# Scan set-up of a four-layer kernel: selection mask, time-step weights, softplus split, weight preparation placed elsewhere, tail in halves

## The chip, the cores and the metric

The kernel runs on one core of a Trainium2 chip. Its metric is the device time of one execution in microseconds. It was timed three times before the change; the median is 1274.26 us. One further execution was taken with the hardware profiler, and every duration below is from it.

## The reference

The reference is a decoder of four layers (the last two use other formulas), each an attention-like sublayer and a feed-forward sublayer, on x of 4 x 256 x 256. The change lies in the first sublayer, a selective scan, and in the preparations of the second and third. With `ctx` of 4 x 256 x 128 and LayerNorm(x) as gate input z, the first computes:

```
xz   = ctx @ in_proj_w.T                         # 1024 tokens x 256 channels
u    = silu(depthwise_conv4(xz) + conv_b)        # causal, within a batch
dt,B,C = split(u @ x_proj_w.T, [8, 16, 16])
dt   = softplus(dt @ dt_proj_w.T + dt_proj_b)
for each of 16 states n:   h_n[t] = exp(-exp(A_log)[n]*dt[t]) * h_n[t-1] + dt[t]*u[t]*B[t,n]
y    = (sum_n h_n * C[:,n] + D*u) * silu(z)
x    = x + tanh(g_xattn[0]) * y
```

The second sublayer is LayerNorm, a linear layer 256 x 256 in which activations, kernel and bias are rounded to 8-bit integers by their own scales, a relu, a second such rounding, and the gated addition to x. The third is an attention with 16 heads whose keys and values come from `ctx`.

## The kernel before, in words

Everything is written out by hand for five engines, with semaphores between them; each engine executes its instructions in the order of the program. The names of the functions end in the engine. `sublayer_end` (L121) is a barrier of four engines after each sublayer. All loads of the first sublayers are issued at the start by SyncE, in the order of `load_list` (L2470).

The channels (2 groups g of 128) lie on partitions, the 1024 tokens on the free axis. An f32 matmul shows as two records in the profile. The order of the first sublayer is:

1. GpSimd builds the constants (L217) and then `m_sel`, a 96 x 4096 mask of zeros and ones (L302 to L308), with a memset and three affine selects. It is used from L350 on.
2. VectorE computes the rotation angles of the last layer (L141), 32 elements in a row of short instructions; ScalarE takes their sines (L162) as its first work after the Tanh of the gains and then copies the in-projection out of PSUM (L388). VectorE then convolves (L437, L440), ScalarE applies Silu (L393).
3. TensorE computes B and C (L331), the 8-wide time step (L336), and from a copy of that (L403) the 256-wide time step (L342). Banks 4 to 7 of PSUM hold it.
4. VectorE splits B and C into three bf16 parts (L454 to L461) and computes softplus (L465 to L484) as max(v,0) + log1p(exp(-|v|)); exp and ln are ScalarE's (L409, L411), and a polynomial serves where exp(-|v|) is under 1/64. L486 gives dt*u. Then `m_ready` opens the scan.
5. The loop over 16 states: TensorE copies row n of B and of C to all partitions (L350). ScalarE makes the decay (L417) and copies C (L427). VectorE multiplies dt*u by B (L497) and scans (L503), GpSimd multiplies the scan's result by C (L319), and TensorE adds it up in PSUM (L358).
6. The tail: VectorE multiplies by silu(z) (L509), TensorE transposes (L378), VectorE adds to X (L514) and takes the statistics of the next LayerNorm (L171).

The second sublayer begins with a preparation on VectorE (L563 to L577): scales of the kernel and the bias, rounding, and copies out of PSUM of what TensorE transposed. TensorE then runs `rms_prepare_tensor`, which belongs to the third sublayer: 8 transposes of `ctx`, 16 of the value weights (L849), and 16 matmuls that multiply value and output weights per head, "the fold" (L852). ScalarE copies each of these seven steps out (L865). The rounded activations (L592 to L588), their transposes (L648), the matmuls (L656) and the second rounding (L600 on) follow.

Of the kernel before, what the change touches and what calls it, by code (L numbers as in the profile page):

```python
# [40 lines left out]
def build(nc, a, out):  # L41
    with ExitStack() as ctx:
# [217 lines left out]
        m_an = c0.take(G * NS, "p (g n) -> p g n", g=G)  # L260
        m_dd = c0.take(G * P, "p (g n) -> p g n", g=G)
        m_z = c0.take(G * TOK)

        m_v, m_abs, m_e, m_l = m_da, m_dbu, m_h, m_hc
        m_bcf, m_r1 = m_cv[:, 0, :], m_cv[:, 1, :]
        m_dtl = m_pad.rearrange("p g b l -> p (g b l)")[:, 0:TOK]
# [9 lines left out]
        m_bcf_ready = sem("m_bcf_ready")  # L276
        m_dtl_ready = sem("m_dtl_ready")
        m_dtproj = sem("m_dtproj")
        m_abs_ready = sem("m_abs_ready")
# [12 lines left out]
        hc_ready = sem("hc_ready")  # L292
        hc_free = sem("hc_free")
# [6 lines left out]
        def mamba_gpsimd(pool):  # L300

            nc.gpsimd.memset(m_sel[0:3 * 2 * NS, :], 0.0)  # L302
            pool.drain()
            v = m_sel[0:3 * 2 * NS, :].rearrange("k (r m) -> k r m", m=P)
            for j in range(3):
                nc.gpsimd.affine_select(out=v, in_=v, compare_op=ALU.not_equal, fill=1.0, base=-2 * NS * j,
                                        pattern=[[-1, 2 * NS], [0, P]], channel_multiplier=1)
                pool.drain()  # L308
            pool.drain().then_inc(m_sel_ready, 1)
            stats_gpsimd(pool, 0)  # L310
            pool.sem_inc(hc_ready, 2 * G)
            with pool.Fori(0, NS // 2) as i:
                for s in range(2):
                    n = 2 * i + s
                    pool.wait_ge(c_copied, n + 1)
                    for g in range(G):
                        pool.wait_ge(da_free, n * G + (G + g + 1))
                        pool.wait_ge(hc_free, n * G + (g + 1))
                        nc.gpsimd.tensor_tensor(m_hc[:, g, :], m_h2[s][:, g, :], m_cs[:, s, :], ALU.mult).then_inc(hc_ready, 1)  # L319

        def mamba_tensor(pe):
# [6 lines left out]
            pe.wait_ge(m_silu, 1)  # L328
# [5 lines left out]
            for n in range(HALF):  # L334
                for g in range(G):
                    last = nc.tensor.matmul(PS[0:R, HALF + n, :], w_dtl[:, g, :], m_u[:, g, n * BANK:(n + 1) * BANK],  # L336
                                            start=g == 0, stop=g == G - 1)
            last.then_inc(m_xproj, 1)
            pe.wait_ge(m_dtl_ready, 1)
            for g in range(G):  # L340
                for n in range(HALF):
                    last = nc.tensor.matmul(PS[:, 4 + HALF * g + n, :], w_dt[:, g * P:(g + 1) * P],  # L342
                                            m_dtl[0:R, n * BANK:(n + 1) * BANK], start=True, stop=True)
            last.then_inc(m_dtproj, 1)
            pe.sem_inc(hc_free, G)
            pe.wait_ge(m_abs_ready, 1)
# [7 lines left out]
            def accumulate(n):  # L354
                for g in range(G):
                    pe.wait_ge(hc_ready, n * G + (2 * G + g + 1))
# [6 lines left out]
            rows(NS, 2, c_ready)  # L363
            for g in range(G):
# [9 lines left out]
            accumulate(NS - 1)  # L374
            pe.wait_ge(m_gated, 1)
            for t in range(NT):
                for g in range(G):
                    last = nc.tensor.transpose(PS[:, t // 2, (t % 2) * D + g * P:(t % 2) * D + (g + 1) * P],  # L378
                                               m_y[:, g, t * P:(t + 1) * P], ident[:, :])
            last.then_inc(m_turned, 1)  # L380

        def mamba_scalar(act):
            tables(act, "silu")
            angles_scalar(act)
            for g in range(G):
# [4 lines left out]
                last.then_inc(m_padded, 1)  # L390
            for g in range(G):
                act.wait_ge(m_conved, g + 1)
                nc.scalar.activation(m_u[:, g, :], m_cv[:, g, :], ACT.Silu, bias=m_cols[:, g, KW:KW + 1])  # L393
            act.drain().then_inc(m_silu, 1)
            act.wait_ge(stats_ready, 1)
            with act.Fori(0, NT) as t:
                normalise(t, 0, ACT.Silu, m_z[:, bass.ds(t * D, D)])
            act.drain().then_inc(m_z_ready, 1)
            arrived(act, "m1")
            tables(act, "exp")  # L400
            nc.scalar.activation(m_an[:, :, :], w_al[:, :, :], ACT.Exp).then_inc(m_an_exp, 1)
            act.wait_ge(m_xproj, 2)
            nc.scalar.activation(m_dtl[0:R, :], PS[0:R, HALF:2 * HALF, :].rearrange("p a b -> p (a b)"),  # L403
                                 ACT.Copy).then_inc(m_dtl_ready, 1)
            nc.scalar.activation(m_bcf[0:96, :], PS[0:96, 0:HALF, :].rearrange("p a b -> p (a b)"),
                                 ACT.Copy).then_inc(m_bcf_ready, 1)

            act.wait_ge(m_abs_ready, 1)
            nc.scalar.activation(m_e[:, :, :], m_abs[:, :, :], ACT.Exp, scale=-1.0).then_inc(m_exp_ready, 1)  # L409
            act.wait_ge(m_u1_ready, 1)  # L410
            nc.scalar.activation(m_l[:, :, :], m_abs[:, :, :], ACT.Ln).then_inc(m_ln_ready, 1)  # L411
            act.wait_ge(m_ready, 1)
# [8 lines left out]
            with act.Fori(0, NS // 2) as i:  # L421
                for s in range(2):
# [5 lines left out]
                                         ACT.Copy).then_inc(c_copied, 1)  # L428

        def mamba_vector(dve):  # L430
            nc.vector.memset(m_pad[:, :, :, 0:KW - 1].rearrange("p g b l -> p (g b) l"), 0.0)
            angles_vector(dve)
            arrived(dve, "m0")
            for g in range(G):
# [7 lines left out]
                last.then_inc(m_conved, 1)  # L442
            arrived(dve, "x")
            with dve.Fori(0, NT) as t:
                tile_stats(t)
            stats_vector(dve, 0)
            dve.wait_ge(m_an_exp, 1)
            nc.vector.tensor_scalar(m_an[:, :, :], m_an[:, :, :], -1.0, None, ALU.mult)
            dve.wait_ge(consts_ready, 1)
            for g in range(G):  # L450
                nc.vector.tensor_scalar(m_dd[:, g, :], ident[:, :], m_cols[:, g, KW + 2:KW + 3], None, ALU.mult)

            dve.wait_ge(m_bcf_ready, 1)
            nc.vector.tensor_copy(m_split[0:96, :], m_bcf[0:96, :])  # L454
            dve.drain()
            nc.vector.tensor_tensor(m_r1[0:96, :], m_bcf[0:96, :], m_split[0:96, :], ALU.subtract)
            dve.drain()
            nc.vector.tensor_copy(m_mid[0:96, :], m_r1[0:96, :])
            dve.drain()
            nc.vector.tensor_copy(m_split[32:64, :], m_mid[32:64, :])  # L460
            nc.vector.tensor_tensor(m_split[64:96, :], m_r1[64:96, :], m_mid[64:96, :], ALU.subtract)  # L461

            dve.wait_ge(m_dtproj, 1)
# [2147 lines left out]
```

## Time and profile before

| | us |
|---|---|
| median of three runs | 1274.26 (1274.0 to 1275.72) |
| the profiled execution, its own time | 1274.3 |
| its span | 1272.4 |
| VectorE busy | 871.4 (68%) |
| TensorE matmuls busy | 1016.4 (80%) |
| ScalarE busy | 617.8 (49%) |
| GpSimd busy | 291.0 (23%) |

The span is the time between the first and the last recorded instruction. Times in rows are counted from the span's start. The busy shares are means over very different stages, so a stage is read by itself. In this profile the first sublayer ends at 237.8 us and the second at 284.4 us. An engine's busy share doesn't say whether it sets the end; the chain of waits does.

### The profile page before, as it was taken

What the parts mean: (1) busy time and instruction counts of PE and PEld (TensorE: products, weight loads), DVE (VectorE), ACT (ScalarE), POOL (GpSimd) and SP (SyncE); (2) the same over time, 40 slices, a digit from 0 to 9 for tenths busy, and PEclk for the clock granted to TensorE, in tenths of its full rate; (3) what the DMA queues carried; (4) which work ended last, traced back from release to release, by engine and by line L of the source; (5) the groups of instructions that cost most, each with busy time, mean ns of one, the idle gap of its engine ahead of it and who ended that gap; (6) DMA issues with size and microseconds to landing.
All of it is one profiled execution on the core that took longest, in us unless ns stands there. A gap on an engine that the chain in (4) does not pass through costs nothing.

```text
span 1272.4 us, 17855 instructions
## 1 busy us (share of the span) xinstructions
PE 1016.4 (80%) x5568; PEld 695.3 (55%) x5576; DVE 871.4 (68%) x1586; ACT 617.8 (49%) x1463; POOL 291.0 (23%) x223
## 2 busy tenths in 40 slices
PE   2727676427999999999889699887888888799596
PEld 0202222424888888888745566555555555567264
DVE  7599997674888888787623377776776667767411
ACT  2323332215565566566431276665666656577421
POOL 5037777001111111111100342232031231210000
PEclk7667878667999999999989989988988798999799
DMA  8400000400000000000010000000000000000000
GB/s 269 99 0 0 0 0 0 167 1 1 1 2 1 1 1 1 2 1 1 13 54 1 0 1 1 1 1 1 1 1 2 1 2 1 2 1 2 1 1 33
DMA packets 21714, 21.18 MB, mean 17 GB/s; under 512 B 7608, under 2 KB 17792, under 8 KB 21632
## 3 DMA queue, kind: packets, MB, share of 16 engines
q1 hardware_dynamic: 21632, 20.16, 5.1%
q8 instruction: 43, 0.70, 0.2%
q14 instruction: 39, 0.32, 0.1%
HBM read 19.10 MB, written 1.05 MB: 16 GB/s over the span
## 4 chain that ended last, share of the span: by engine, by line
PE 57%; DVE 17%; DVEq 8%; ACT 6%; issue 6%; POOL 3%; ACTq 2%; POOLq 2%
PE PS L1809 6%; PE PS L1819 5%; PE PS L943 4%; PE PS L923 3%; PE PS L1300 3%; PE PS L953 3%; PE PS L905 3%; PE PS L358 3%; PE PS L1833 3%; PE PS L962 2%; PE PS L2455 2%; PE PS L2462 2%; DVEq L494 2%; POOL WORK L319 2%; PE PS L933 2%
## 5 line engine op out<-in xcount | busy, mean ns | idle before, releaser
L2206 DVE TENSOR_REDUCE WORK<-PS 128x2 f32<-128x512 f32 (+1 forms) x192 | 129.1, 674 | 69.7 <-PE PS L1809 69.2
L2017 ACT ACTIVATE WORK<-PS,WORK 128x256 f32<-128x256 f32 (+1 forms) x384 | 156.6, 477 | 8.4 <-DVE WORK L2206 8.2
L1819 PE MATMUL PS<-ident,WORK 128*128 128x128 f32 x768 | 118.4, 294 | 7.5 <-DVE ARENA L2274 3.6
L319 POOL TENSOR_TENSOR WORK<-WORK 128x1024 f32<-128x1024 f32 x32 | 103.7, 3259 | 82.3 <-DVE WORK L503 82.3
L358 PE MATMUL PS<-WORK,ident 128*128 128x512 f32 x128 | 85.1, 817 | 45.5 <-POOL WORK L319 45.5
L1809 PE MATMUL PS<-WORK 32*128 32x256 f32 (+1 forms) x768 | 112.9, 419 | 5.9 <-ACT WORK L1992 2.9
L1819 PEld LDWEIGHTS PS<-ident,WORK 128*128 128x128 f32 x768 | 89.9, 149 | 44.3 <-issue 38.6
L897 POOL TENSOR_TENSOR WORK<-WORK 128x256 f32<-128x256 f32 x64 | 45.7, 715 | 286.0 <-ACT WORK L1012 285.4
L503 DVE TENSOR_TENSOR_SCAN WORK<-WORK 128x1024 f32<-128x1024 f32 x32 | 92.9, 2943 | 4.4 <-issue 4.4
L1809 PEld LDWEIGHTS PS<-WORK 32*128 32x128 f32 x768 | 68.4, 195 | 41.9 <-issue 23.8
L2025 ACT ACTIVATE WORK<-PS 128x512 f32<-128x512 f32 x96 | 57.4, 598 | 60.8 <-PE PS L1819 60.5
L417 ACT ACTIVATE WORK<-WORK 128x1020 f32<-128x1020 f32 x32 | 36.6, 1147 | 99.7 <-DVE WORK L503 81.3
L358 PEld LDWEIGHTS PS<-WORK,ident 128*128 128x128 f32 x128 | 31.1, 261 | 93.9 <-POOL WORK L319 65.5
L1025 ACT ACTIVATE WORK<-PS,WORK 128x256 f32<-128x256 f32 x128 | 70.4, 554 | 10.0 <-DVE WORK L1103 10.0
L953 PE MATMUL PS<-ARENA,WORK 128*128 128x256 f32 x256 | 70.9, 399 | 0.5 <-ACT WORK L1034 0.5
L2214 DVE COPY WORK<-PS 128x512 f32<-128x512 f32 x96 | 65.7, 684 | 5.0 <-PE PS L1819 5.0
L943 PE MATMUL PS<-WORK 128*128 128x256 f32 x256 | 66.7, 383 | 2.8 <-DVE WORK L1109 2.8
L905 PE MATMUL PS<-XT,ARENA 128*128 128x256 f32 x256 | 66.5, 384 | 0.6 <-ACT WORK L1018 0.6
L923 PE MATMUL PS<-WORK 128*128 128x256 f32 x256 | 65.6, 379 | 0.0
L192 POOL TENSOR_TENSOR rstd<-st,mhalf 128x8 f32<-128x8 f32 x6 | 9.9, 1643 | 230.0 <-DVE st L182 230.0
L943 PEld LDWEIGHTS PS<-WORK 128*128 128x128 f32 x256 | 47.1, 191 | 23.5 <-issue 13.5
L1099 DVE TENSOR_REDUCE WORK<-PS 128x2 f32<-128x512 f32 x64 | 44.1, 689 | 22.1 <-PE PS L923 21.4
(316 smaller groups left out, 2082.9 us busy)
## 6 DMA issues: line engine op xcount, KB each, us to landing
ARENA<-in_L_qkv SPq DMA_DIRECT2D x1, 4096.0 KB, 16.6
ARENA<-in_L_wo SPq DMA_DIRECT2D x1, 2048.0 KB, 22.1
ARENA<-in_L_w SPq DMA_DIRECT2D x2, 1024.0 KB, 6.4
X<-in_x SPq DMA_DIRECT2D x1, 1024.0 KB, 6.5
WORK<-in_L_gate SPq DMA_DIRECT2D x1, 1024.0 KB, 5.3
WORK<-in_L_up SPq DMA_DIRECT2D x1, 1024.0 KB, 7.9
WORK<-in_L_down SPq DMA_DIRECT2D x1, 1024.0 KB, 10.1
out<-X SPq DMA_DIRECT2D x1, 1024.0 KB, 5.0
```

Source lines behind the costliest of these rows:

```text
L319: nc.gpsimd.tensor_tensor(m_hc[:, g, :], m_h2[s][:, g, :], m_cs[:, s, :], ALU.mult).then_inc(hc_ready, 1)
L358: last = nc.tensor.matmul(PS[:, 4 + HALF * g + k, :], ident[:, :], m_hc[:, g, k * BANK:(k + 1) * BANK], start=False, stop=False, skip_grou ...
L503: nc.vector.tensor_tensor_scan(m_h2[s][:, g, :], m_da[:, g, :], m_dbu[:, g, :], 0.0, ALU.mult, ALU.add).then_inc(da_free, 1)
L905: last = nc.tensor.matmul(PS[:, query_bank(n), 0:S], w_qkv[:, h, k * P:(k + 1) * P], XT[:, k, b * S:(b + 1) * S], start=k == 0, stop=k == 1)
L923: last = nc.tensor.matmul(PS[:, n % 2, l * S:(l + 1) * S], r_q[:, n % 3, l * P:(l + 1) * P], r_knt[:, n // GH % 3, n % GH, :], start=True, ...
L943: last = nc.tensor.matmul(PS[:, 3, 0:S], r_ctx[:, LT * b + k, :], r_pt[:, n % 2, k, :], start=k == 0, stop=k == LT - 1)
L953: last = nc.tensor.matmul(PS[:, 4, l * D:(l + 1) * D], r_ut[:, n % 2, l * P:(l + 1) * P], w_om[:, h, :], start=h == 0 and l == 0, stop=h = ...
L1025: nc.scalar.activation(r_p[:, n % 2, l, :], PS[:, n % 2, l * S:(l + 1) * S], ACT.Exp, bias=r_nb[:, n % 4, l:l + 1], scale=r_rq[:, n % 4, l ...
L1809: last = nc.tensor.matmul(PS[:, n % AHEAD, l * S:l * S + L.keys], qt[rows, c % 2, g, l * P:(l + 1) * P], km[rows, c % 2, g, j, 0:L.keys], ...
L1819: last = nc.tensor.transpose(bank(("turn", n))[:, k * S + l * P:k * S + (l + 1) * P], pr[:, n % AHEAD, l, k * P:(k + 1) * P], ident[:, :])
L2017: last = nc.scalar.activation(pr[:, n % AHEAD, l, 0:keys], PS[:, n % AHEAD, l * S:l * S + keys], ACT.Exp, bias=nm[:, n % AHEAD, l:l + 1])
L2206: nc.vector.tensor_reduce(nm[:, n % AHEAD, :], PS[:, n % AHEAD, :].rearrange("p (l k) -> p l k", l=LT)[:, :, 0:where(n)[0].keys], AX.X, AL ...
```

## The change

It touches sublayers one to three up to the start of the third. What each engine does changes as follows.

- The mask: VectorE adds three slices of the identity into `m_rows`, and one ScalarE copy spreads it to `m_sel`. GpSimd's memset and selects are gone. ScalarE's first table load is that of Silu; sines and Tanh come after the copies of the in-projection.
- The time step: TensorE transposes the 8-wide weights, multiplies them with the other factor into one 256 x 256 weight `m_wdt`, and computes the time step straight from u, group by group as Silu delivers it, ahead of B and C.
- Softplus: abs (with the bias) and max(v,0) are taken by ScalarE from PSUM (Abs, Relu), exp per group; ScalarE also takes the bf16 copies of the split. VectorE keeps the polynomial and the additions.
- Silu(z) moves on ScalarE from before the scan to behind its last copy of C, with a table load.
- The second sublayer's weight preparation moves into the scan's set-up: scales on VectorE behind the convolution, rounding on GpSimd, transposes on TensorE, copies on VectorE. The third sublayer's 16 transposes and the fold move there too, ahead of the first rows of B; the transposes of `ctx` move to the end of the second sublayer.
- The last state is multiplied by C on VectorE instead of GpSimd. The tail works by channel group and by half of the tokens. `Fori` loops over tiles are written out.
- Two buffers of the fourth sublayer change their place in memory.

```diff
         def mamba_gpsimd(pool):
-            nc.gpsimd.memset(m_sel[0:3 * 2 * NS, :], 0.0)
-            for j in range(3):
-                nc.gpsimd.affine_select(out=v, in_=v, ...)
+            fq_weights_gpsimd(pool)
             stats_gpsimd(pool, 0)
...
         def mamba_tensor(pe):
+            pe.wait_ge(m_padded, G)
+            for g in range(G):
+                last = nc.tensor.transpose(PS[0:R, 2, g * P:(g + 1) * P], w_dtl[:, g, :], ident[:, :])
+            last.then_inc(m_dtlt_ps, 1)
+            pe.wait_ge(m_dtlt_ready, 1)
+            for g in range(G):
+                last = nc.tensor.matmul(PS[:, 3, g * D:(g + 1) * D], m_dtlt[0:R, g * P:(g + 1) * P], w_dt[:, :],
+                                        start=True, stop=True)
+            last.then_inc(m_wdt_ps, 1)
+            pe.wait_ge(m_wdt_ready, 1)
+            for k in range(G):
+                pe.wait_ge(m_silu, k + 1)
+                for g in range(G):
+                    for n in range(HALF):
+                        last = nc.tensor.matmul(PS[:, 4 + HALF * g + n, :], m_wdt[:, k, g * P:(g + 1) * P],
+                                                m_u[:, k, n * BANK:(n + 1) * BANK], start=k == 0, stop=k == G - 1)
+                    if k == G - 1:
+                        last.then_inc(m_dtproj, 1)
             ... (B and C as before; the 8-wide product and L342 are gone)
+            fq_weights_tensor(pe)
+            rms_turn_tensor(pe)        # waits for the loads and m_pos_ready, 16 transposes
+            rms_fold_tensor(pe)        # waits for f_w_ready, 16 matmuls in 4 steps
             pe.sem_inc(hc_free, G)
-            pe.wait_ge(m_abs_ready, 1)
+            pe.wait_ge(m_split_ready, 1)
...
             rows(0, 0, b_ready)
+            pe.wait_ge(r_prep_sb, PREP)
             rows(NS, 2, c_ready)
...
         def mamba_scalar(act):
+            nc.scalar.activation(m_sel..., m_rows[0:96, :].unsqueeze(2).broadcast_to(...), ACT.Copy)
             ... (copies of the in-projection, of m_dtlt and m_wdt, sines, Tanh, Silu per group)
+            for g in range(G):
+                act.wait_ge(m_dtproj, g + 1)
+                nc.scalar.activation(m_abs[:, g, :], step_inputs(g), ACT.Abs, bias=m_cols[:, g, KW + 1:KW + 2])
+                act.drain()
+                nc.scalar.activation(m_e[:, g, :], m_abs[:, g, :], ACT.Exp, scale=-1.0).then_inc(m_exp_ready, 1)
             act.wait_ge(m_u1_ready, 1)
             nc.scalar.activation(m_l[:, :, :], m_abs[:, :, :], ACT.Ln).then_inc(m_ln_ready, 1)
+            act.wait_ge(m_xproj, 1)
+            nc.scalar.activation(m_split[0:96, :], PS[0:96, 0:HALF, :]..., ACT.Copy).then_inc(m_high, 1)
+            for g in range(G):
+                last = nc.scalar.activation(m_pos[:, g, :], step_inputs(g), ACT.Relu, bias=...)
+            last.then_inc(m_pos_ready, 1)
+            rms_prepare_scalar(act, 0, 2)
+            act.wait_ge(m_rest, 1)     # two copies of 32 x 1024, then .then_inc(m_mids, 1)
+            rms_prepare_scalar(act, 2, PREP)
             act.wait_ge(m_ready, 1)
...
         def mamba_vector(dve):         # order behind the convolution
+            fq_scales_vector(dve)
             ... (statistics of x; stats_vector; m_dd; waits for m_exp_ready 2; the polynomial)
+            nc.vector.tensor_tensor(m_r1[0:96, :], PS[0:96, 0:HALF, :]..., m_split[0:96, :], ALU.subtract)
+            fq_turned_vector(dve)
             ... (the two instructions of m_e)
+            dve.wait_ge(m_mids, 1)
+            nc.vector.tensor_tensor(m_split[64:96, :], m_r1[64:96, :], m_mid[64:96, :], ALU.subtract)
+            nc.vector.tensor_tensor(flat(m_dt), flat(m_pos), flat(m_e), ALU.add)
...
+            for g in range(G):         # the last state
+                states(NS - 1, 1, g)
+                dve.wait_ge(hc_free, (NS - 1) * G + (g + 1))
+                nc.vector.tensor_tensor(m_hc[:, g, :], m_h2[1][:, g, :], m_cs[:, 1, :], ALU.mult).then_inc(hc_last, 1)
...
+        def fq_weights_gpsimd(pool):
+            pool.wait_ge(f_s_ready, 1)
+            for j in range(2):         # three tensor_scalar of 128 x 256 each
+                integer_weights(f_kqt[:, j, :], w_k0[:, j, :], f_s[:, 6 + j:7 + j], f_tmp[:, j, :])
+                last = nc.gpsimd.tensor_scalar(f_skm[:, j, :], ones[:, :], f_s[:, 3 + j:4 + j], None, ALU.mult)
+            pool.drain().then_inc(f_kq_ready, 1)
+            integer_weights(f_bq[:, :], w_b0[:, :], f_s[:, 8:9], f_tmp[:, 0, :])
+            nc.gpsimd.tensor_scalar(f_bq[:, :], f_bq[:, :], f_s[:, 5:6], None, ALU.mult).then_inc(f_bq_ready, 1)
```

## Rows read from the trace of the kernel before

**Rows 1.** Windows view, by stage: engines' busy us (count), granted TensorE clock, DMA.
```profile
43.00:55.00 12.00, 7.06 (x10) 2.19 (x9) 9.00 (x8) 1.01 (x2) 0.00 (x0) 0.50 0.24 23
112.00:225.00 113.00, 77.44 (x152) 29.01 (x149) 98.74 (x48) 37.03 (x35) 81.79 (x26) 0.80 0.00 0
```

**Rows 2.** Timeline of the start: start us, us, engine, line, work [idle before].
```profile
6.06 3.83 POOL L306 TENSOR_SCALAR_AFFINE_SELECT WORK<-WORK 96x4096 bf16<-96x4096 bf16 x1 [0.19 <-issue]
6.25 3.68 DVE L150 TENSOR_SCALAR a_turns<-a_turns 128x32 f32<-128x32 f32 x1
7.36 6.10 PE L325 MATMUL PS<-w_ctxT,w_in 128*128 128x512 f32 x8 [7.36 <-DMA w_m_cols<-in_L_cols]
19.00 2.07 ACT L388 ACTIVATE WORK<-PS 128x512 f32<-128x512 f32 x4
20.20 0.76 DVE L437 TENSOR_SCALAR WORK<-WORK,w_m_cols 128x1024 f32<-128x1024 f32 x1 [1.71 <-ACT WORK L388]
25.80 4.00 DVE L440 SCALAR_TENSOR_TENSOR WORK<-WORK,w_m_cols 128x1024 f32<-128x1024 f32 x3
```

**Rows 3.** The same view, set-up of the scan.
```profile
42.66 6.93 PE L342 MATMUL PS<-WORK,w_dt 8*128 8x512 f32 x8 [1.86 <-ACT WORK L403]
54.51 1.91 ACT L409 ACTIVATE WORK<-WORK 128x2048 f32<-128x2048 f32 x1 [10.99 <-DVE WORK L468]
56.45 1.23 DVE L471 TENSOR_SCALAR WORK<-WORK 128x2048 f32<-128x2048 f32 x1 [1.98 <-ACT WORK L409]
58.89 7.03 DVE L476 SCALAR_TENSOR_TENSOR WORK<-WORK 128x2048 f32<-128x2048 f32 x3
77.93 2.18 ACT L417 ACTIVATE WORK<-WORK 128x1020 f32<-128x1020 f32 x2 [18.31 <-DVEq L489]
```

**Rows 4.** Groups by line and shape: count, busy us, mean ns, idle before.
```profile
L393 ACT ACTIVATE WORK<-WORK,w_m_cols 128x1024 f32<-128x1024 f32 x2 | 2.3, 1150 | 7.6 <-DVE WORK L440 7.6
L202 ACT ACT_TABLE_LOAD x2 | 2.6, 1283 | 0.1
L897 POOL TENSOR_TENSOR WORK<-WORK 128x256 f32<-128x256 f32 x64 | 45.7, 715 | 286.0 <-ACT WORK L1012 285.4 <-PE PS L912 0.7
L1380 POOL COPY w_m_rep<-w_ctxT 128x128 f32<-128x128 f32 x4 | 1.0, 295 | 0.1
```

**Rows 5.** Timeline of the last states of the scan.
```profile
210.47 1.98 PE L358 MATMUL PS<-WORK,ident 128*128 128x512 f32 x4 [1.70 <-POOL WORK L319]
211.05 6.00 DVE L503 TENSOR_TENSOR_SCAN WORK<-WORK 128x1024 f32<-128x1024 f32 x2 [0.27 <-issue]
215.03 6.46 POOL L319 TENSOR_TENSOR WORK<-WORK 128x1024 f32<-128x1024 f32 x2 [2.31 <-DVE WORK L503]
219.24 5.99 PE L358 MATMUL PS<-WORK,ident 128*128 128x512 f32 x8 [4.48 <-POOL WORK L319]
```

**Rows 6.** The same view, the tail of the first sublayer.
```profile
225.26 2.36 DVE L509 TENSOR_TENSOR WORK<-PS,WORK 128x1024 f32<-128x1024 f32 x2 [8.21 <-PE PS L358]
227.70 3.41 PE L378 MATMUL PS<-ident,WORK 128*128 128x128 f32 x16 [2.48 <-DVEq L512]
231.15 2.35 DVE L514 SCALAR_TENSOR_TENSOR X<-PS,tg,X 128x2048 f32<-128x2048 f32 x1 [3.53 <-PE PS L378]
233.87 3.88 DVE L171 BATCH_NORM_STATS2 bn<-X  x8 [0.37 <-issue]
```

**Rows 7.** The same view, the second sublayer.
```profile
241.22 2.08 ACT L196 ACTIVATE WORK<-X,nmr,rstd  x4 [30.77 <-DVE nmr L187]
247.69 1.22 DVE L592 TENSOR_REDUCE WORK<-WORK 128x4 f32<-128x1024 f32 x1
251.45 7.07 PE L852 MATMUL PS<-ARENA,WORK 128*128 128x256 f32 x32
261.71 1.66 DVE L600 SCALAR_TENSOR_TENSOR WORK<-PS,WORK 128x256 f32<-128x256 f32 x4 [4.31 <-PE PS L656]
271.68 1.41 DVE L171 BATCH_NORM_STATS2 bn<-X 128x6 f32<-128x256 f32 x4
```

More of the change, by code:

```diff
@@ L402, in mamba_scalar @@
[L402 to L409, printed above, removed]
+                nc.scalar.activation(m_u[:, g, :], m_cv[:, g, :], ACT.Silu, bias=m_cols[:, g, KW:KW + 1]).then_inc(m_silu, 1)
@@ L410, in mamba_scalar @@
             act.wait_ge(m_u1_ready, 1)
             nc.scalar.activation(m_l[:, :, :], m_abs[:, :, :], ACT.Ln).then_inc(m_ln_ready, 1)
+            act.wait_ge(m_xproj, 1)
+            nc.scalar.activation(m_split[0:96, :], PS[0:96, 0:HALF, :].rearrange("p a b -> p (a b)"),
+                                 ACT.Copy).then_inc(m_high, 1)
+            for g in range(G):
+                last = nc.scalar.activation(m_pos[:, g, :], step_inputs(g), ACT.Relu, bias=m_cols[:, g, KW + 1:KW + 2])
+            last.then_inc(m_pos_ready, 1)
@@ L428, in mamba_scalar @@
                                          ACT.Copy).then_inc(c_copied, 1)
+            tables(act, "silu")
+            act.wait_ge(stats_ready, 1)
+            for t in range(NT):
+                last = normalise(t, 0, ACT.Silu, m_z[:, t * D:(t + 1) * D])
+            last.then_inc(m_z_ready, 1)
         def mamba_vector(dve):
+            dve.wait_ge(consts_ready, 1)
+            nc.vector.tensor_tensor(m_rows[:, :], ident[:, 0:2 * NS], ident[:, 2 * NS:4 * NS], ALU.add)
+            dve.drain()
+            nc.vector.tensor_tensor(m_rows[:, :], m_rows[:, :], ident[:, 4 * NS:6 * NS], ALU.add).then_inc(m_rows_ready, 1)
             nc.vector.memset(m_pad[:, :, :, 0:KW - 1].rearrange("p g b l -> p (g b) l"), 0.0)
@@ new lines, in fq_weights_tensor @@
+        def fq_weights_tensor(pe):
+            pe.wait_ge(f_kq_ready, 1)
+            for k in range(2):
+                for j in range(2):
+                    nc.tensor.transpose(PSB[:, 2, k * D + j * P:k * D + (j + 1) * P], f_kqt[:, j, k * P:(k + 1) * P],
+                                        ident_b[:, :])
+            for j in range(2):
+                last = nc.tensor.matmul(PS[:, 3, j * P:(j + 1) * P], f_skm[:, j, :], ident[:, :], start=True, stop=True)
+            last.then_inc(f_w_turned, 1)
@@ new lines, in rms_fold_tensor @@
+        def rms_fold_tensor(pe):
+            pe.wait_ge(f_w_ready, 1)
+            for i in range(2, PREP):
+                pe.wait_ge(r_prep_sb, 2 if i == 2 else i - 2)
+                b = prep_bank(i)
+                out = PS[:, b:b + 2, :].rearrange("p a b -> p (a b)")
+                for j in range(4):
+                    h = 4 * (i - 2) + j
+                    last = nc.tensor.matmul(out[:, j * D:(j + 1) * D], r_wvt[:, h, :], w_om[:, h, :], start=True, stop=True)
+                last.then_inc(r_prep_ps, 1)
@@ L2495, in _ @@
         def _(act):
-            arrived(act, "gains")
-            nc.scalar.activation(tg[:, :], tg[:, :], ACT.Tanh).then_inc(gains_ready, 1)
+            tables(act, "silu")
             mamba_scalar(act)
```

305 lines of the change are left out of this document (151 added, 154 removed).

## The prediction

> **What bounds the kernel now.** I read the stages in windows first. From 43 to 55 us the engines take turns: VectorE is busy 9.00 us of 12, ScalarE 1.01, and TensorE works 7.06 at a granted clock of 0.50, its lower level of 1.2 GHz [rows 1]. Before the first decay ScalarE waits 18.31 us for VectorE, which goes through softplus alone [rows 3]. In the scan, 112 to 225 us, VectorE is busy 98.74 and GpSimd 81.79 of 113 us [rows 1]. Then I read the timeline. At the start a 32-element VectorE instruction takes 3.68 us while a 3.83 us select of GpSimd runs beside it [rows 2]; the sines and so the copies of the in-projection (19.00 us) come behind this, although the matmuls were done at 13.5. The convolution runs from 20.20 to 29.8. The time step passes two matmul stages and a copy, ends at 49.6, and the first decay starts at 77.93 [rows 3]. In the scan the first of two scans ends only at 215.03, where GpSimd's product can start, and that product ends only after the second scan [rows 5]: 6.00 us for two scans, 6.46 for two products, and a period of 8.8 us. They exclude each other. The change leaves this period alone, so all its effect lies before 77.93 and after 211.
>
> **The set-up, step by step, in the profiled execution's own clock.** GpSimd's selects go. The angles are then nine short instructions behind a load at 4.3 us, done about 7 us. ScalarE spreads the mask: 2048 elements take 1.91 us [rows 3], so 4096 take 3.8, from 2.9 to 6.8 us, beside the loads. In-projection as before, 7.36 to 13.5 [rows 2]; its second product is out by 10.8, and with a copy of 0.6 us the convolution of group 0 can start at 11.5. Two groups take 9.6 us (20.20 to 29.8), so it ends at 21.1 instead of 29.8.
>
> ScalarE: last in-projection copy 14.1; the two transposes 0.7, copy 0.4, two matmuls with 256 columns at the lower clock 1.7 (half of L342's 0.87 us per record of 512 columns, four records), copy 0.6: 17.7. Sines and Tanh 0.6, Silu of group 0 1.15 [rows 4]: 19.5. That is 3 us later than the convolution alone would allow, and it costs nothing, as group 1 decides. Tanh had a table load of its own before; whether it shares Silu's set no row shows. Bounds: nothing, or two loads of 1.28 us [rows 4], of which the wait for group 1 would hide most; I take nothing.
>
> TensorE: the first half of the time step is four matmuls, eight records, from cold, 6.1 us like L325 [rows 2]: 19.5 to 25.8, and u of group 1 is there at 22.3. The second half at the higher clock takes 3.5 us (the four records in 1.98 [rows 5], twice, less their fixed part): 29.3. Abs and exp of group 0 fit in between; group 1's abs (1.1) and exp (1.15) end at 32.1. At the lower clock throughout it would be 33.2 + 2.5 = 35.8.
>
> VectorE has the convolution until 21.1, scales 1.8 (reductions of 512 and 256 elements, 0.9 by the 1.22 for 1024 [rows 7], and short ones), statistics of x 3.1 (twice 1.41 [rows 7], and a start), then stats_vector, which waits for GpSimd's power, which now stands behind twelve weight instructions. No row has a GpSimd tensor_scalar of 128 x 256. From below: a copy of half the width takes 0.295 us; from above: a two-input product of this width 0.715 [rows 4]. I take 0.5, nearest to twice the copy less its fixed part; with drains 6.3 us from 22.9, then the power, about 1.7 with its wait, nmr and m_dd 0.7, and 1 us of mutual blocking: 32.8. So GpSimd's branch and the exp branch end together, 32.8 and 32.1. Bounds of the first: 30 (0.3 us each) and 38.9 (rival B).
>
> From 32.8 VectorE's queue is the path until m_ready: two tensor_scalar of 1.22 us [rows 3], seven two-input instructions of 2048 elements that remain (three and one of the polynomial, two on m_e, the addition of m_pos) and dt*u, eight at 2.29 = 18.3; two subtractions of 1024 elements at 1.2 (half of 2.29 and a start), two copies of together 0.8, 0.3 for small ones, drains 0.8. Sum 2.4 + 18.3 + 2.4 + 0.8 + 0.3 + 0.8 = 25.0; m_ready at 57.8, first decay at 58.0. What VectorE loses from its queue is v, abs and three of the copies of the split, with their waits; its polynomial stays.
>
> Beside it ScalarE: Ln until 36, high part 37, Relu 39.2. TensorE: B and C until 32.8, f_kq work until 34.5, then waits for Relu, as its banks are needed. The 16 transposes run from 39.3, cold at first, until about 45. The fold waits for f_w_ready (VectorE, 46.7) and takes 7.07 us at the higher clock [rows 7]: 53.8. The rows of B are out at 54.8, before 58.0. So fold and weights cost nothing while TensorE keeps its clock. At the lower clock (14.1 us) the fold ends at 60.8, and rows of B at 61.7: 3.7 us lost. ScalarE's last fold copy, queued ahead of the first decay, would go the same way. Set-up: 77.9 - 58.0 = 19.9 us gained; bounds 10 (GpSimd's branch late by 6.1, and a cold fold's 3.7 on top, since f_w_ready shifts with it) and 22 (exp out at 31 and the short end of GpSimd's branch).
>
> **The tail**, in times of before. The first scan of the last state ends at 215.0, VectorE's product takes 1.3 (half of 2.29 and a drain), the second scan 2.1 (from 215.03 to 217.05 before [rows 5]), its product 1.3: 219.8. Before, GpSimd ended at 221.5 and TensorE's sums at 225.2, which had fallen to the lower clock (5.99 us at 219.24 against 1.98 for four records [rows 5]). Now sums of group 0 run beside the second scan, those of group 1 from 219.9: 221.9 warm (1.98 [rows 5]), 223.4 cold. Gating of group 1 1.2 us: 223.2. Transposes at 0.21 us [rows 6]: the first half is complete at 224.5. X addition 1.2 [rows 6], four statistics 1.41 [rows 7], twice, with drains: 230.2 against 237.8 [rows 6]. That is 7.6 us warm; cold sums and transposes make it 3.5. I take 6.5, since pauses of 1.7 us left the clock high [rows 5]. Silu(z), a table load of 1.28 [rows 4] and eight tiles at twice 2.08 [rows 7], from 210.5, is ready at 216: nothing.
>
> **The second sublayer.** VectorE's first reduction at 247.69 [rows 7] waited for its own weight work; the first half of the normalised x is there at 243.4 (241.22 + 2.08). So the rounding starts 4.2 us earlier and ends at 253.3. Before, TensorE was then held by the fold until 258.4. Now transposes 0.6 to 1.1, matmuls 0.9 to 1.7: L600 at 255.6 instead of 261.71, 6.1 us (5.6 to 6.6). The transposes of ctx and their copy are hidden behind 22 us of VectorE work.
>
> **Sum.** 19.9 + 6.5 + 6.1 = 32.5 us; 1274.3 - 32.5 = 1241.8. The profiled execution's 1274.3 equals the median of runs within 0.1, and the 1.9 us around the span (1274.3 - 1272.4) stay. I predict 1242.
>
> **A rule of the skill.** The trace shows one case of blocking of VectorE by GpSimd [rows 2] and scans against products [rows 5]. The Trainium skill, "SBUF — State Buffer", section on the two sides of ports, says a VectorE instruction with two SBUF inputs and a GpSimd one that reads SBUF lock each other out for a whole instruction. By that rule the moved rounding speaks against itself: GpSimd's twelve instructions and the st instructions would be serialised. By the rule each of six short VectorE instructions waits for one of 0.5 us: 3 us instead of the 1 us above, and 1244 instead of 1242, as all of it lies ahead of the power. The trace agrees as far as it goes: the L150 case has one SBUF input and waited all the same.
>
> **Rivals.** A: TensorE is cold in set-up and tail. For it: 43 to 55 us ran at 0.50 after a pause of 1.86 us [rows 1, 3]; against it: the four records after a pause of 1.70 us in 1.98 [rows 5]. For the tail: 5.99 us for eight records at 219.24 [rows 5]. It gives 19.9 - 3.7 = 16.2, tail 3.5, second sublayer 5.6: 25.3, 1249. Chance 0.22. B: GpSimd's weight work holds stats_vector. Twelve instructions at 0.715 us and drains take 9.3, six blocked ones 4.3, and 2.4 follows: 22.9 + 16.0 = 38.9 instead of 32.8, 6.1 us lost, 1248. For it: the product's 0.715 us [rows 4]; against: these are one-input instructions. Chance 0.15. C, the other sign: GpSimd's tensor_scalar with a scalar per partition is slow as such. VectorE and the whole path wait for it. Each of the twelve costs the path 12 times its excess; all of the gain is gone once one takes 0.5 + (32.5 / 12) = 3.2 us. The highest comparable row, a select of 3.83 us, has 4096 elements [rows 2]; at 3.8 us each the path loses 39.6, 1281. Against it: 0.715 for a product. Chance 0.03. D: the change doesn't do what it says: the fold moved into the set-up merely exchanges places, on the path there because f_w_ready stands behind the polynomial in VectorE's queue; then 7.1 of the gain returns, 1249. It is against the 4 us of room worked out above; chance 0.08.
>
> **How the numbers follow.** Forecast 0.50 (1238 to 1246), A 0.22, B 0.15, D 0.08, C 0.03, and 0.02 that losses together leave no change. The bounds of the parts add to 36.2 us (1238) and 19.1 (1255), which takes in A, B and D; below I put 2 us more for the scan's period, which the change leaves alone but which stands fifteen times. Range 1236 to 1255. A difference under 0.2%, 2.5 us, can't be told from none. Faster 0.95, same 0.02, slower 0.03.
>
> **What would show it.** The chain of angle instructions ends near 7 us and the convolution at 21; first decay at 58; the fold about 7 us long and ended before 58 (14 us: A); the wait of nmr for GpSimd ends near 32 (B, if 36 or more); GpSimd's tensor_scalar at 0.5 us; the last X statistics 230.2 - 19.9 = 210; the scan period 8.8 us. A shift of the period by 0.2 us would move the result by 3 us, and a lower clock in the later sublayers would make the sum wrong without any of these steps failing.

## The result and the profile after

The changed kernel takes 1243.18 us (median of four runs, 1242.91 to 1244.73) against 1274.13 before; the ratio is 0.9766, 95% interval 0.9738 to 0.9795. Forecast were 1242 us and a range of 1236 to 1255. The profiled execution after took 1244.73 us with a span of 1243.0, so it is 1.5 us above its median. Runs of the kernel before scatter more than its first three showed: in two later sessions eleven each lay between 1261.6 and 1278.0, and their medians on the three chips of the experiments were 1270.83, 1269.88 and 1269.59. Against these the changed kernel gains 27.6 and 25.9 us, in the two sessions that had both, and not the 31 of the first comparison.

Cut at the same events in both profiled executions (first decay; first scan of the last state; end of the statistics of the first and of the second sublayer), the spans differ as follows.

| stretch | before, us | after, us | gained | forecast |
|---|---|---|---|---|
| start to first decay | 77.93 | 60.34 | 17.6 | 19.9 |
| to the last state's first scan | 133.1 | 133.0 | 0.2 | 0 |
| tail | 26.7 | 18.3 | 8.4 | 6.5 |
| second sublayer | 46.6 | 40.8 | 5.8 | 6.1 |
| the rest | 988.0 | 990.6 | -2.6 | 0 |

The timeline of the kernel after, set-up of the scan (columns as in [rows 2]):

```profile
2.78 3.62 ACT L407 ACTIVATE WORK<-w_m_rows 96x4096 bf16<-96x4096 f32 x1 [0.69 <-DVE w_m_rows L477]
4.93 0.18 DVE L150 TENSOR_SCALAR a_turns<-a_turns 128x32 f32<-128x32 f32 x1
...
11.35 0.75 DVE L484 TENSOR_SCALAR WORK<-WORK,w_m_cols 128x1024 f32<-128x1024 f32 x1 [4.64 <-ACT WORK L413]
...
18.46 8.92 PE L350 MATMUL PS<-WORK 128*128 128x512 f32 x16 [2.36 <-ACT WORK L425]
...
22.79 0.48 POOL L629 TENSOR_SCALAR WORK<-w_k,w_f_s 128x256 f32<-128x256 f32 x1 [20.59 <-DVEq L620]
23.43 1.08 POOL L631 TENSOR_SCALAR WORK<-WORK 128x256 f32<-128x256 f32 x1 [0.16 <-issue]
24.67 0.86 POOL L633 TENSOR_SCALAR WORK<-WORK 128x256 bf16<-128x256 f32 x1 [0.16 <-issue]
...
29.02 1.06 ACT L435 ACTIVATE WORK<-WORK 128x1024 f32<-128x1024 f32 x1
...
33.55 1.67 POOL L192 TENSOR_TENSOR rstd<-st,mhalf 128x8 f32<-128x8 f32 x1
...
35.25 0.17 DVE L187 SCALAR_TENSOR_TENSOR nmr<-st,rstd 128x8 f32<-128x8 f32 x1 [7.96 <-POOL rstd L192]
35.33 0.48 DVE L496 TENSOR_SCALAR WORK<-ident,w_m_cols 128x128 f32<-128x128 f32 x2
35.72 1.22 DVE L499 TENSOR_SCALAR WORK<-WORK 128x2048 f32<-128x2048 f32 x1
...
49.39 8.86 PE L924 MATMUL PS<-ARENA,WORK 128*128 128x256 f32 x32 [3.80 <-DVE w_f_sk L625]
...
58.28 1.02 ACT L932 ACTIVATE ARENA<-PS 128x1024 f32<-128x1024 f32 x1 [0.70 <-PE PS L924]
...
60.34 2.18 ACT L455 ACTIVATE WORK<-WORK 128x1020 f32<-128x1020 f32 x2 [1.03 <-DVEq L526]
```

What to see: the angle instruction that took 3.68 us beside a select [rows 2] takes 0.18 us without one, and the convolution starts at 11.35 instead of 20.20. The last exp ends at 30.1 us, but VectorE waits 7.96 us for GpSimd's power (`rstd`, the inverse root of the variance), which stands behind twelve weight instructions, and starts the polynomial at 35.72. From there to the first decay it is 24.6 us. The fold ends at 58.25 and ScalarE's last copy at 59.3, one microsecond ahead of the decay. The lines are cuts of a longer view; `...` marks what is left out.

The tail after, the same view, answering to [rows 5, 6]:

```profile
193.30 3.94 DVE L539 TENSOR_TENSOR_SCAN WORK<-WORK 128x1024 f32<-128x1024 f32 x1 [0.22 <-issue]
...
197.33 1.23 DVE L556 TENSOR_TENSOR WORK<-WORK 128x1024 f32<-128x1024 f32 x1
198.48 2.29 DVE L539 TENSOR_TENSOR_SCAN WORK<-WORK 128x1024 f32<-128x1024 f32 x1
198.62 1.98 PE L378 MATMUL PS<-WORK,ident 128*128 128x512 f32 x4 [0.42 <-DVE WORK L556]
...
202.13 1.98 PE L378 MATMUL PS<-WORK,ident 128*128 128x512 f32 x4 [1.54 <-DVE WORK L556]
203.96 1.04 PE L400 MATMUL PS<-ident,WORK 128*128 128x128 f32 x8
204.16 1.23 DVE L561 TENSOR_TENSOR WORK<-PS,WORK 128x1024 f32<-128x1024 f32 x1 [0.94 <-PE PS L378]
...
210.16 1.41 DVE L171 BATCH_NORM_STATS2 bn<-X 128x6 f32<-128x256 f32 x4
```

What to see: the last sums take 1.98 us for four records each, where the eight took 5.99 before [rows 5]; eight transposes take 1.04 us where sixteen took 3.41 [rows 6]. In the second sublayer the first reduction is no longer behind weight work, and the scaling of the matmul's result (L600 before, L679 after) starts 18.2 us after the statistics (before: 24.0, [rows 7]):

```profile
217.24 1.22 DVE L671 TENSOR_REDUCE WORK<-WORK 128x4 f32<-128x1024 f32 x1 [2.59 <-ACTq L702]
...
229.75 1.66 DVE L679 SCALAR_TENSOR_TENSOR WORK<-PS,WORK,w_f_sk 128x256 f32<-128x256 f32 x4 [2.83 <-PE PS L725]
```

### The profile page after: what moved, and what is told of

Its sections match the earlier page's. It is cut to its first block, busy times and chain, and to the rows that moved or that the text cites. A ratio compares the mean times of both kernels' runs of the same rounds, so it can differ in the third digit from the quotient of the medians.

```text
span 1243.0 us, 17750 instructions
## 1 busy us (share of the span) xinstructions
PE 1007.4 (81%) x5582; PEld 693.6 (56%) x5582; DVE 853.3 (69%) x1573; ACT 626.9 (50%) x1472; POOL 278.8 (22%) x229
## 4 chain that ended last, share of the span: by engine, by line
PE 54%; DVE 17%; DVEq 13%; issue 6%; ACT 5%; ACTq 2%; POOL 1%; POOLq 1%
DVEq L529 7%; PE PS L1888 6%; PE PS L1898 6%; PE PS L1021 4%; PE PS L1001 4%; PE PS L1379 4%; PE PS L1031 3%; PE PS L983 3%; PE PS L1912 3%; PE PS L2534 2%; PE PS L1040 2%; PE PS L2541 2%; PE PS L1011 2%; PE PS L1386 2%; DVE WORK L532 2%
## 5 line engine op out<-in xcount | busy, mean ns | idle before, releaser
L378 PE MATMUL PS<-WORK,ident 128*128 128x512 f32 x128 | 75.8, 737 | 51.9 <-POOL WORK L322 50.0
L322 POOL TENSOR_TENSOR WORK<-WORK 128x1024 f32<-128x1024 f32 x30 | 97.2, 3260 | 62.7 <-DVE WORK L539 62.7
L975 POOL TENSOR_TENSOR WORK<-WORK 128x256 f32<-128x256 f32 x64 | 45.6, 713 | 286.7 <-ACT WORK L1091 285.9
L378 PEld LDWEIGHTS PS<-WORK,ident 128*128 128x128 f32 x128 | 27.8, 233 | 94.9 <-POOL WORK L322 68.1
```

## The experiments

All are edits of the changed kernel. Times are medians of five or six runs; the ratio is to the kernel before, on the same chip. "Decay" is the start of the first decay in the trace. Runs sent together shared a chip: the first four, the next four, the last four.

### The changed kernel again

> The changed kernel itself, beside the variants below on one chip. Both theories: 1243 us, first decay at 60.3 us, period of the scan 8.8 us, second sublayer ending near 252 us. Its stretch from there to the end took 990.6 us against 988.0 before, in one profile each; if that is noise, it comes out between 987 and 992 here.

1243.22 us, ratio 0.9786 (0.9764 to 0.9807); decay 60.45. The rest took 989.0 us. Nothing before the second sublayer's end had moved by more than 0.2 us, so 1.6 of the 2.6 us that the rest lost in the first comparison are scatter of one kernel. A third execution of it, below, had a rest of 985.4 us, less than the 988.0 of the one trace of before: no loss in the rest is shown.

### Statistics first

```diff
-            fq_weights_gpsimd(pool)
             stats_gpsimd(pool, 0)
+            fq_weights_gpsimd(pool)
...
-            fq_scales_vector(dve)
             ... (statistics of x)
-            stats_vector(dve, 0)
+            stats_vector(dve, 0, lambda: fq_scales_vector(dve))
```

> Statistics of x and GpSimd's power ahead of the second sublayer's weight work; same instructions otherwise. Theory: in the changed kernel VectorE stands from 27.3 to 35.25 us behind GpSimd's twelve weight instructions, while exp was ready at 30.1. So the polynomial starts at 30 to 31 instead of 35.7, the first decay comes at 55 to 56 instead of 60.3, and the run at 1238 to 1239. Rival 1, mutual blocking: the weight instructions now lie beside the polynomial and take it back, 1241 or more. Rival 2: the fold (ended at 58.3) or the exp branch was the limit anyway, 1243.

1239.30 us, ratio 0.9756 (0.9736 to 0.9776), 3.9 us under the changed kernel beside it. The polynomial started at 28.50, 7.3 us earlier, but the decay at 57.45, only 3.0 earlier. Its timeline:

```profile
28.50 1.35 DVE L498 TENSOR_SCALAR WORK<-WORK 128x2048 f32<-128x2048 f32 x1 [1.25 <-ACT WORK L435]
...
31.26 7.17 DVE L503 SCALAR_TENSOR_TENSOR WORK<-WORK 128x2048 f32<-128x2048 f32 x3
...
34.06 2.91 POOL L630 TENSOR_SCALAR WORK<-WORK 128x256 f32<-128x256 f32 x1 [0.16 <-issue]
...
43.02 0.42 DVE L623 COPY w_f_kq<-PS 128x512 bf16<-128x512 bf16 x1 [1.06 <-PE PS L650]
...
47.60 8.76 PE L923 MATMUL PS<-ARENA,WORK 128*128 128x256 f32 x32 [1.21 <-ACT WORK L931]
...
49.64 1.22 DVE L515 TENSOR_TENSOR WORK<-WORK 32x1024 bf16<-32x1024 f32 x1 [1.18 <-ACT WORK L448]
...
55.65 0.07 DVE L523 MEMSET WORK<- 128x8 f32 x1
...
56.40 1.02 ACT L931 ACTIVATE ARENA<-PS 128x1024 f32<-128x1024 f32 x1 [0.70 <-PE PS L923]
...
57.45 2.18 ACT L455 ACTIVATE WORK<-WORK 128x1020 f32<-128x1020 f32 x2
```

What to see: beside the polynomial a GpSimd instruction of 1.08 us takes 2.91, while VectorE's three take 7.17 against 7.02 alone: here GpSimd pays. Its kernel weights are ready at 41.3 instead of 29.5, TensorE's queue (weights, value transposes, fold) slides behind them, and the decay follows ScalarE's last fold copy without idle time. The theory on the wait was right, the whole time near the forecast, but 4.3 of 7.3 us were taken back, a mixture of both rivals. VectorE's queue from the polynomial to its last instruction took 27.2 us instead of 24.3: it waits 1.06 us for the transposed weights and 1.18 for ScalarE's copies of the split, which stand behind the late value copies, and its instructions beside GpSimd's lose some 0.6. ScalarE's last fold copy, late as well, adds 1.4.

The rule cited in the prediction (the Trainium skill, "SBUF — State Buffer", section "SBUF: two separate sides") says that whichever of the two engines starts first holds the shared port pair for its whole instruction, while the other waits. The trace agrees for GpSimd: its instruction of 34.06 ends at 36.97, 0.93 us after the VectorE instruction that was running when it began. It doesn't agree for VectorE: the next one, from 36.11, took 2.33 us against 2.29 alone although GpSimd's ran beside it until 36.97. So the cost came down on the other engine than I had weighed.

### GpSimd's weight work made longer

```diff
             nc.gpsimd.tensor_scalar(f_bq[:, :], f_bq[:, :], f_s[:, 5:6], None, ALU.mult).then_inc(f_bq_ready, 1)
+            for _ in range(4):
+                pool.drain()
+                nc.gpsimd.tensor_scalar(f_tmp[:, 0, :], f_tmp[:, 0, :], MAGIC, Q8, ALU.subtract, ALU.min)
```

> Four more GpSimd instructions like the 1.08 us one, on a buffer no one reads any more, behind the weight work and ahead of the power. Theory that GpSimd's branch sets the start of the polynomial: each costs the path its 1.08 us and a drain, 5.0 us in all: 1248. Rival, that exp or the fold sets it: under 1 us.

1247.56 us, ratio 0.9817 (0.9793 to 0.9841); decay 65.33, 4.9 us later. The polynomial starts at 40.72 instead of 35.8. The first decay moves one for one with GpSimd's queue: this branch sets the start of the polynomial in the changed kernel.

### The fold back in the second sublayer

```diff
-            rms_turn_tensor(pe)        # in mamba_tensor, with their copies on ScalarE
-            rms_fold_tensor(pe)
...
         def fq_tensor(pe, u):
+            rms_turn_tensor(pe)
+            rms_fold_tensor(pe)
```

> The third sublayer's 16 transposes and the fold are back in the second sublayer, behind its start; the second sublayer's own weights stay in the set-up. Theory: they had room in the set-up, so the first decay stays within 1 us of 60.3; in the second sublayer the fold is in front of the transposes of the activations again, with seven copies less one on ScalarE, and costs 3 us there: 1246. Rival D of the prediction, that the fold is on the path in the set-up: the first decay comes 3 us or more earlier and the sum is 1243 or less.

1247.17 us, ratio 0.9818 (0.9797 to 0.9839). Decay 60.45, as in the control; the second sublayer 45.5 instead of 40.8 us. So the fold had room in the set-up although it ran 8.86 us; rival D falls. Its move is worth 4.7 us, more than the 3 I expected: in this run the fold took 9.11 us in the second sublayer, from 222.15, and the transposes of the activations stood behind it.

### Value transposes ahead of the weight transposes

Statistics first, and in `mamba_tensor`:

```diff
-            fq_weights_tensor(pe)
             rms_turn_tensor(pe)
+            fq_weights_tensor(pe)
             rms_fold_tensor(pe)
```

> Statistics first, as in the run before, and on TensorE the 16 transposes of the value weights ahead of the second sublayer's weight transposes instead of behind them. In that run the polynomial had started 7.2 us earlier (28.5 us), but the first decay only 2.9 us (57.45), behind ScalarE's last fold copy, as the fold started at 47.6 behind the weights that GpSimd delivered at 41.3. Theory: the fold now starts near 44, ends near 53, the first decay comes at 55 and the run at 1237. Rival: GpSimd's late weights (41 us) and VectorE's copies behind them hold the fold all the same, and it stays at 1239.

1235.07 us, ratio 0.9733 (0.9693 to 0.9772). This is the fastest version here, 8 us under the changed kernel by medians of different chips. Decay 55.73, with 0.84 us of waiting for VectorE: the queue of VectorE sets the end again, not the fold. The trace gives 4.7 us against the changed kernel up to the decay; the rest of the 8 lies in the later sublayers, of which below.

### All preparation back

Weights, transposes and fold are all at the start of the second sublayer, in the order of before.

> The whole preparation of the next sublayers (weights of the second, transposes and fold of the third) is back at the start of the second sublayer, in its order of before; mask, time step, softplus and tail stay as changed. Theory: the set-up then starts its polynomial when exp is ready, near 30 instead of 35.7, and the first decay comes near 54.5; the second sublayer takes 46.6 us again instead of 40.9. The two cancel: 1243, so that in the order as changed the moves brought nothing. Rival, the prediction's own account, in which the move costs the set-up nothing to 3 us and gives 6.1: 1246 to 1249.

1242.88 us, ratio 0.9785 (0.9747 to 0.9824). Decay 54.90 (polynomial from 30.51); second sublayer 46.2 us.

```profile
30.51 1.23 DVE L491 TENSOR_SCALAR WORK<-WORK 128x2048 f32<-128x2048 f32 x1 [3.66 <-ACT WORK L430]
...
54.90 2.18 ACT L448 ACTIVATE WORK<-WORK 128x1020 f32<-128x1020 f32 x2 [8.85 <-DVEq L517]
```

What to see: VectorE now waits for exp (3.66 us), not for GpSimd. The moves gained 5.4 us in the second sublayer and lost 5.5 in the set-up: in the order of the change they brought nothing, and in the order of the run before they bring nearly all of it (decay at 55.73, 0.8 us later than here). The rival, the prediction's own account in which the moved preparation costs the set-up 0 to 3 us, falls: it cost 5.4.

### The mask on GpSimd

```diff
+            (memset and three affine_select of m_sel, as before, ahead of fq_weights_gpsimd)
...
-            nc.scalar.activation(m_sel..., m_rows..., ACT.Copy)
```

> The mask is built by GpSimd's memset and three selects again, and ScalarE's copy is gone; all else as changed, the sines stay behind the in-projection's copies. Theory: VectorE's angles are held by the selects until 18.3 us as before, the convolution starts at 18.5 instead of 11.35, and everything up to the first decay comes 7 us later: 1250. Rival: the wait of VectorE for GpSimd later (8 us) swallows part of it, under 4 us; that can only be if the weight work were not itself behind the convolution, which it is.

1248.27 us, ratio 0.9830 (0.9788 to 0.9871). The convolution starts at 18.68 instead of 11.35, the polynomial at 43.06, the decay at 67.68, 7.3 us later than in the first trace after. The mask's term is 7.3 us on the path.

```profile
18.68 0.75 DVE L485 TENSOR_SCALAR WORK<-WORK,w_m_cols 128x1024 f32<-128x1024 f32 x1 [0.20 <-issue]
...
67.68 2.18 ACT L459 ACTIVATE WORK<-WORK 128x1020 f32<-128x1020 f32 x2 [0.47 <-DVEq L527]
```

### The last product on GpSimd, twice

```diff
             weighted(NS - 2, 0)
+            weighted(NS - 1, 1)
...
-            accumulate(NS - 1, hc_last)
+            accumulate(NS - 1)
```

> The last state's product with C is GpSimd's again, the halves of the tail stay. Theory: its first product is held by the second scan and the second follows at 6.46 us for both, so TensorE's last sums start 1.7 to 2 us later and, after a pause of 4.5 us, at the lower clock: the tail gets 2 to 4 us longer, 1245 to 1247. Rival: the halves alone give the tail's gain, under 1 us.

1239.43 us, ratio 0.9762 (0.9722 to 0.9802). In the trace the tail was longer, as forecast: 21.2 us against 18.3. The whole was 4 us shorter than the changed kernel's, which no theory had. The stretch behind the second sublayer took 983.7 us against 990.6 and 989.0. So I repeated both on one chip:

> The changed kernel again, beside the next one on the same chip. The kernel with the last product on GpSimd ran at 1239.4 us although its tail ended 2.9 us later; it won 5 us behind the second sublayer, in stretches that no kernel here changes (983.7 us against 989.0 of the changed kernel). Theory A, the kernel itself settles into another alignment there: the changed kernel stays at 1242 to 1244 on this chip too, and the next one at 1239. Theory B, the chip of that session: both come out within 1.5 us of 1243 and 1246, in their order by the tail.

> The last state's product on GpSimd, unchanged from the earlier run. The tail in the trace: 2.9 us longer again (statistics of x ended 21.2 us after the last state's first scan began, against 18.3). Theory A: 1239 in the whole; theory B: 1246.

1243.66 us (six runs from 1239.67 to 1244.54), ratio 0.9802 (0.9761 to 0.9843), and 1240.78 (1239.99 to 1243.33), ratio 0.9778 (0.9737 to 0.9819). The tail of the second was 22.4 us this time. The medians lie in the order of theory A, 2.9 us apart instead of 3 to 5, but in single executions each kernel takes both values: the profiled one of the changed kernel was its 1239.67, with a rest of 985.4 us, and that of the other its 1243.33, with 985.5. The power of GpSimd marks the start of some later sublayers: below, of the fourth, of the pipelined layers behind it, and of a stage near the end. These are those of the control of the first session, of this one, and of the first run with the last product on GpSimd:

```profile
602.22 1.64 POOL L192 TENSOR_TENSOR rstd<-st,mhalf 128x8 f32<-128x8 f32 x1 [15.29 <-DVE st L182]
683.54 1.64 POOL L192 TENSOR_TENSOR rstd<-st,mhalf 128x8 f32<-128x8 f32 x1 [75.13 <-DVE st L182]
1157.95 1.66 POOL L192 TENSOR_TENSOR rstd<-st,mhalf 128x8 f32<-128x8 f32 x1 [62.44 <-DVE st L182]
```

```profile
603.36 1.64 POOL L192 TENSOR_TENSOR rstd<-st,mhalf 128x8 f32<-128x8 f32 x1 [15.29 <-DVE st L182]
682.64 1.64 POOL L192 TENSOR_TENSOR rstd<-st,mhalf 128x8 f32<-128x8 f32 x1 [73.16 <-DVE st L182]
1155.39 1.66 POOL L192 TENSOR_TENSOR rstd<-st,mhalf 128x8 f32<-128x8 f32 x1 [60.96 <-DVE st L182]
```

```profile
605.30 1.64 POOL L192 TENSOR_TENSOR rstd<-st,mhalf 128x8 f32<-128x8 f32 x1 [15.28 <-DVE st L182]
684.49 1.64 POOL L192 TENSOR_TENSOR rstd<-st,mhalf 128x8 f32<-128x8 f32 x1 [73.04 <-DVE st L182]
1155.08 1.66 POOL L192 TENSOR_TENSOR rstd<-st,mhalf 128x8 f32<-128x8 f32 x1 [60.96 <-DVE st L182]
```

What to see: the fourth sublayer, a feed-forward (first to second power), took 81.3 us in one execution and 79.3 and 79.2 in the others; the pipelined layers behind it (second to third) took 474.4, 472.8 and 470.6. No instruction of theirs was changed. The windows view of the fourth sublayer for the same three executions (length; TensorE's busy time and records; granted clock; DMA share and GB/s) shows what differs:

```profile
602.22:683.54 81.32, 74.17 (x252) 0.92 0.08 26
603.36:682.64 79.28, 71.44 (x244) 0.96 0.07 26
605.30:684.49 79.19, 71.44 (x244) 0.96 0.08 26
```

The shorter stretches have the higher granted clock, and TensorE is busy 2.7 us less, for eight records fewer in the window. The fastest version, with the value transposes first, has 79.3 us at 0.96 as well; the first trace after and all preparation back have 81.5 and 81.6 at 0.92. Over the whole stretch behind the second sublayer TensorE worked 871.1 and 872.7 us in the two slower executions of the changed kernel and 865.4 in its faster one, for 5232 records each. So the scatter lies in TensorE's own time, and in the fourth sublayer it goes with the granted clock; why the clock was granted differently was not isolated. A difference of a few microseconds between whole times of such variants is no proof of a step; the trace's stretches are.

### The tail in one piece

```diff
+            pe.wait_ge(m_gated, G)
             for g in range(G):
-                pe.wait_ge(m_gated, g + 1)
...
-            for h in range(2):         # addition to X and statistics by halves
+            (one addition of 2048 elements, eight statistics)
```

> Last product on VectorE as changed, but the transposes wait for both groups, and the addition to x and the statistics are done whole, as before. Theory: the transposes of group 0 (1.0 us) fall behind the gating, the first statistics wait for all of the addition; the tail gets 2 to 3 us longer in the trace (from 18.3 to about 21). Rival: halves bring nothing since VectorE is busy throughout, under 0.5 us. The whole time follows the trace only within the few us that the later sublayers scatter.

1244.80 us, ratio 0.9807 (0.9766 to 0.9848). The tail took 19.3 us (193.27 to 212.54) against 18.3. So the halves are worth 1.0 us and not 2 to 3, between theory and rival: the eight transposes that fall behind the gating take 1.0 us at the higher clock, and VectorE's own work is as long in halves as in one. Of the tail's 8.4 us, 2.9 to 4.1 are the last product's, by the two runs with it on GpSimd, and 1.0 the halves'. These add up only if the parts don't hang together, which no run tried. Of the remaining 3.3 to 4.5, the trace of this run shows 2.6: sixteen transposes in 1.97 us against 3.41, and eight statistics, written out, in 2.71 against 3.88 in a loop [rows 6]. The gating of group 0 beside the sums of group 1 (1.2 us) is the likely rest; it was not tried alone.

```profile
205.39 1.97 PE L400 MATMUL PS<-ident,WORK 128*128 128x128 f32 x16 [1.32 <-DVE WORK L560]
207.40 2.35 DVE L565 SCALAR_TENSOR_TENSOR X<-PS,tg,X 128x2048 f32<-128x2048 f32 x1 [2.06 <-PE PS L400]
209.83 2.71 DVE L171 BATCH_NORM_STATS2 bn<-X 128x6 f32<-128x256 f32 x8
```

### Value, abs and max on VectorE

```diff
-                nc.scalar.activation(m_abs[:, g, :], step_inputs(g), ACT.Abs, bias=...)
-                last = nc.scalar.activation(m_pos[:, g, :], step_inputs(g), ACT.Relu, bias=...)
+            (on VectorE, after m_dd: two tensor_scalar from PSUM, one scalar_tensor_tensor, then the wait for exp)
```

> Value with bias, its abs and the max with 0 are VectorE's again (two instructions from PSUM, one of 2048 elements, and the max inside the later addition); exp, ln and the split stay as changed. Theory: they come after VectorE's wait for GpSimd (35.7 us), and exp then follows them, so the whole 2.5 + 2.3 + 2.2 for exp and the hand-overs land on the path: first decay 7 to 8 us later, near 68. Rival: the 5.6 us of room that exp had (30.1 against 35.7) absorb most of it, under 3 us; that holds only for what could be done before VectorE is free.

1249.32 us, ratio 0.9839 (0.9797 to 0.9881). Polynomial 42.48, decay 67.11, 6.8 us later; the room of exp absorbed next to nothing of the 7.0 us that the three steps were put at, since VectorE could not start before GpSimd let it go. The time step straight from u, the third part of the set-up, was not undone alone.

## Why the prediction was right

The total came out, and most steps with it; one term of the set-up was mis-sized, one statement on the moved weights was wrong, and part of the agreement is luck. In order:

- **The mask and the angles**: forecast 8.7 us at the convolution, measured 8.85; on the path it is worth 7.3 (the mask on GpSimd).
- **The exp branch**: forecast 32.1, measured 30.1. Sixteen records took 8.92 us instead of 9.6, and ScalarE was done with the small weights at 16.7 instead of 17.7.
- **GpSimd's branch**: forecast 32.8, measured 35.7. This is the term of the sum that was mis-sized: twelve instructions with what lies between them took 10.8 us and not 6.3 and 1. Those with two constants took 1.08 us each, above the 0.715 us that I had from a two-input product. Rival B thus came about by half, by the price of the instruction and not by blocking: VectorE's statistics beside them took 2.71 us for eight, as they did without GpSimd. The six short `st` instructions took 1.7 us instead of 0.9, so 0.8 was lost and not the 3 worked out from the rule; and none of it was on the path, since the power stood behind GpSimd's own queue until 33.6. Rival C's reason is not borne out: the multiply and add with a scalar per partition took 0.48 us, the multiply alone 0.93, far from 3.2. The terms as listed add up to 32.6, not 32.8.
- **"So fold and weights cost nothing"**: wrong for the weights. With all of the preparation back in the second sublayer the first decay came at 54.90, so the move cost the set-up 5.4 us, as much as it gained in the second sublayer. The fold alone cost nothing there (the fold back).
- **VectorE's queue** to the first decay: forecast 25.2, measured 24.6.
- **The fold**: it took 8.86 us, not 7.07, and began 2.7 us later than forecast, with the rest. The granted clock was 0.50 in the transposes ahead of it (41.95 to 45.6), 0.51 until 51.4, 0.60 until 53.2, and 1.00 from there on. The pause of 3.80 us is not needed for this: after one of 0.85 us (value transposes first) the fold took 9.17. That it had room was right (the fold back), by one microsecond and not by four. With the statistics first, that microsecond was gone and it did set the end.
- **The tail**: 8.4 against 6.5; the warm value worked out was 7.6. TensorE ran the last sums and the transposes at its higher clock: 1.00 was granted from 198.6 to 206.6 us, although it had been 0.50 from 192.8 to 196.0, in the sums before. Rival A is refuted there; of the fold it holds for the first half, 1.8 us and not 7.
- **The second sublayer**: 5.8 against 6.1; the fold's move alone is worth 4.7 there, and that of the whole preparation 5.4.
- **The rest**, forecast unchanged, scattered by -2.6 us in the first comparison; with it the errors of set-up (-2.3), tail (+1.9), second sublayer (-0.3) and scan (+0.2) come to 29.4 us of span against 32.5. The time of 1242 is near the median partly because the errors cancel, and because the executions of the kernel before that it starts from (1274.3) lay high in that kernel's scatter; that is luck.

## What to carry to other kernels

Work that is moved to an idle engine "for nothing" stands in that engine's queue, and the first small hand-over behind it pays: here twelve weight instructions ahead of one power cost what the whole move had gained, and swapping two calls on each of two engines, with one more swap on TensorE, brought 4.7 us up to the first decay. After every such reordering, look for what is late next: here it was TensorE's queue, then VectorE's again. Judge small variants by stretches of the trace between the same events, not by whole times.

## What the runs showed of the hardware

- GpSimd's instructions on 128 x 256 f32: 0.48 us for multiply by a column and add, 1.08 for subtract and min with constants, 0.86 for a max with a constant, 0.93 for a multiply by a column.
- The same 1.08 us instruction took up to 2.91 us beside VectorE's two-input instructions of 2.29 us, which lost about 0.05 us each. In the scan, neither engine was spared: two scans took 6.00 us and two products 6.46 [rows 5], where a scan with no product beside it took 2.29.
- A ScalarE copy with a broadcast input of 4096 elements took 3.62 us. The estimate from 1.91 us for 2048 was 3.8.
- Tanh and Sin ran after one load of Silu's table: two loads stand ahead of the scan, at 0.80 and 22.15 us, and none between.
- The stretch behind the second sublayer, with the same 5232 TensorE records, took 985.4 to 990.6 us in three executions of one kernel, TensorE's busy time going from 865.4 to 872.7 with it.
